# One kernel of eight layers: in the third attention, key and value weights of two neighbouring groups share one 256-column product

**Profile.** One profiled execution on the slowest core, in us unless ns is written; L12 is line 12 of the kernel. 1 busy time (PEld: TensorE's weight loads), 2 busy tenths in 40 slices (PEclk: granted clock), 3 DMA queues, 4 the chain that ended last, 5 costly groups with the idle time before them and its releaser, 6 DMA issues. The chain is left out here.

```text
span 1144.6 us, 18785 instructions
## 1 busy us (share of the span) xinstructions
PE 1017.9 (89%) x6173; PEld 821.7 (72%) x6173; DVE 758.7 (66%) x2019; ACT 632.5 (55%) x1824; POOL 525.5 (46%) x582
## 2 busy tenths in 40 slices
PE   4987998198998878899999999999999999998997
PEld 2473555156687657788888888989899777677785
DVE  3757222276657347878888888787877689677444
ACT  1341443002124436779787878888888745553253
POOL 1341677254555353334545454444443236452453
PEclk9999999599998898889999999999999999998999
DMA  9130798920004863010102010102000034005674
GB/s 389 50 125 14 190 220 216 251 60 1 1 1 162 273 220 130 1 60 1 61 1 61 1 61 2 60 2 61 1 24 2 1 125 131 1 1 193 216 277 158
DMA packets 57264, 108.89 MB, mean 95 GB/s; under 512 B 13840, under 2 KB 35216, under 8 KB 55248
## 3 DMA queue, kind: packets, MB, share of 16 engines
q1 hardware_dynamic: 47920, 89.71, 23.8%
q0 software_dynamic: 9248, 18.00, 6.1%
HBM read 79.19 MB, written 27.42 MB: 93 GB/s over the span
## 5 line engine op out<-in xcount | busy, mean ns | idle before, releaser
L3028 POOL TENSOR_TENSOR a_p<-a_p,a_tot 128x128 f32<-128x128 f32 x64 | 50.9, 814 | 204.2 <-DVE a_tot L2650 204.2
L200 PE MATMUL bank<-a_w_high,a_in 128*128 128x128 f32 (+1 forms) x512 | 124.4, 285 | 9.6 <-DVE a_in L2167 4.7
L200 PE MATMUL bank<-a_w_low,a_in 128*128 128x128 f32 (+1 forms) x512 | 120.8, 282 | 0.0
L200 PEld LDWEIGHTS bank<-a_w_high,a_in 128*128 128x128 f32 x512 | 99.0, 193 | 12.3 <-DVE a_in L2167 4.5
L200 PEld LDWEIGHTS bank<-a_w_low,a_in 128*128 128x128 f32 x512 | 99.3, 194 | 0.0
L209 PE MATMUL bank<-const 128*128 128x128 f32 x433 | 63.9, 311 | 32.6 <-DVE x L1045 20.5
L209 PEld LDWEIGHTS bank<-const 128*128 128x128 f32 x433 | 59.0, 164 | 36.9 <-DVE x L1045 21.3
L2701 DVE TENSOR_REDUCE a_top<-bank 128x2 f32<-128x512 f32 (+1 forms) x96 | 56.8, 600 | 29.7 <-PE bank L2489 18.0
L2863 ACT ACTIVATE a_qn<-bank,a_q_shift,a_q_rstd 128x128 f32<-128x128 f32 x128 | 48.3, 461 | 40.0 <-POOL a_q_shift L262 40.0
L2679 DVE TENSOR_SCALAR a_qn<-bank,a_qk_minus,a_qk_rstd 128x128 f32<-128x128 f32 x192 | 64.0, 402 | 5.5 <-POOL a_qk_rstd L259 2.8
L200 PE MATMUL bank<-a_proj_high,a_catq 128*128 128x256 f32 x256 | 63.9, 288 | 1.0 <-issue 1.0
(11 more groups left out here) (427 smaller groups left out, 3039.5 us busy)
## 6 DMA issues: line engine op xcount, KB each, us to landing
experts<-in_experts SPq DMA_DIRECT2D x49, 384.0 KB, 4.4
f_expert<-in_experts SPq DMA_DIRECT2D x31, 384.0 KB, 5.5
third_shelf<-in_groups SPq DMA_DIRECT2D x8, 1024.0 KB, 6.5
f_got<-f_xs SPq DMA_DIRECT2D x10, 516.0 KB, 8.1
third_shelf<-in_groups SPq DMA_DIRECT2D x8, 512.0 KB, 4.3
f_got<-f_ys SPq DMA_DIRECT2D x8, 512.0 KB, 5.3
f_xs<-blank_zero SPq DMA_DIRECT2D x1, 3999.0 KB, 21.3
l_expert<-in_experts SPq DMA_DIRECT2D x10, 384.0 KB, 6.9
```

Of the source, the lines that this page charges most:

```text
L200: ins = pe.matmul(out, lhs, rhs, start=start and n == 0, stop=stop and n == len(pairs) - 1, skip_group_check=shared)
L3028: g_.tensor_tensor(cross_probs(m, ti), cross_probs(m, ti), over(m.tot[n % 2][:, first:first + HPG], SC), ALU.mult).then_inc(*s["cross_weig ...
```

**Timings so far.**

| what | before |
|---|---|
| time, median of 3 runs (range) | 1147.77 us (1147.11 to 1149.47) |
| span of the profiled execution | 1144.6 us |
| mean granted TensorE clock | 0.960 of full speed |
| TensorE products busy | 1017.9 us, 89% |
| TensorE weight loads busy | 821.7 us, 72% |
| VectorE busy | 758.7 us, 66% |
| ScalarE busy | 632.5 us, 55% |
| GpSimd busy | 525.5 us, 46% |
| projection products of the third attention (high and low weights) | 124.4 + 120.8 us, 512 + 512 instructions |
| idle of TensorE before them, for the rounded inputs | 4.7 us |

**Task.**

```python
xq = fp8(clip(ln_out / in_scale))                     # one in_scale for each of q, k, v, qx
q  = ln(linear(ln_out, wq)).reshape(b, s, g, hpg, d)   # b=4, s=256, g=8 groups, hpg=2 heads, d=128
k  = ln(linear(ln_out, wk)).reshape(b, s, g, d)
v  = linear(ln_out, wv).reshape(b, s, g, d)
core = softmax(q k^T / sqrt(d)) v
qx = ln(linear(ln_out, wqx)).reshape(b, s, g, hpg, d)
kx, vx = split(cond @ w_kv_x)                          # 64 context rows for each batch; kx = ln(kx)
xout = softmax(qx kx^T / sqrt(d)) vx
x += linear(fp8(clip(cat(core, xout) / smooth)), wproj)
```

**Patch.** The weights of a group hold, beside q and qx, no longer its own k and v columns. An even group holds the k columns of itself and the next group, an odd group the v columns of the group before and its own; so one product has 256 columns of one kind (`pair`), and its left operand is the input rounded for that kind. ScalarE copies the 512 columns of a unit out of bank 7 into a store `a2_kv` for use now or four units later, and VectorE takes moments and normalises the keys from there. From unit 4 on, the pair product stands at the start of its round instead of behind the q and qx products. Own scores come before cross scores, the cross weights are turned in bank 7 instead of bank 4, and several waits follow this. The inputs are scaled and rounded in eight jobs in a new order, over rounds 0 to 4, with more staging tiles. At the end of the attention the context values of the fourth one are made once for all batches and moved by two transfers, where before they were made twice over in two parts, with a doubled context (`twice`), which is no longer loaded.

```diff
--- before.py
+++ after.py
...
@@ -2132,17 +2132,26 @@
 N_OWN, N_ALL = HPG * S, HPG * (S + SC)
 TOPS = TPB * HPG
 NAMES2 = ("q", "qx", "k", "v")
-COLS2 = {"q": slice(0, HPG * P), "qx": slice(HPG * P, 2 * HPG * P),
-         "k": slice(2 * HPG * P, (2 * HPG + 1) * P), "v": slice((2 * HPG + 1) * P, (2 * HPG + 2) * P)}
+COLS2 = {"q": slice(0, HPG * P), "qx": slice(HPG * P, 2 * HPG * P), "kv": slice(2 * HPG * P, (2 * HPG + 2) * P)}
+FOLDS2 = tuple(COLS2)
+INPUTS2 = (("q", 0), ("k", 0), ("q", 1), ("q", 2), ("k", 1), ("q", 3), ("v", 0), ("v", 1))
+ROUNDED_AT = {1: (2,), 2: (3, 4), 3: (5, 6), 4: (7,)}
+SCALED_AT = {0: (2, 3), 1: (4, 5), 2: (6, 7)}
+FIRST_EARLY = B
+K_LATER, V_LATER = 2, 2 + B
...
+def input_job(b, name):
+    return INPUTS2.index(("q", b) if name in ("q", "qx") else (name, b // 2))
...
+def pair_name(g):
+    return "v" if g % 2 else "k"
+def kv_places(g, b):
+    return b % 2, (V_LATER if g % 2 else K_LATER) + b
+def key_place(n):
+    g, b = divmod(n, B)
+    return K_LATER + b if g % 2 else b % 2
+def value_place(n):
+    g, b = divmod(n, B)
+    return V_LATER + b if g % 2 else b % 2
+def key_unit(n):
+    return n - B if n // B % 2 else n
+def value_unit(n):
+    return n if n // B % 2 else n + B
+def cross_bank(k, n):
+    return k.bank[7 if n < UNITS - 2 else 4]
+def kv_done(r):
+    return min(r + 1 if r >= FIRST_EARLY else r, UNITS)
...
@@ -2303,7 +2360,7 @@
         m.qn = sb("a2_qn", [P, TPB, 5, P])
         m.qt = [sb(f"a2_qt{n}", [P, 2 * HPG, S]) for n in range(2)]
         m.kt = [sb(f"a2_kt{n}", [P, S]) for n in range(2)]
-        m.vs = [sb(f"a2_vs{n}", [P, TPB, D2]) for n in range(5)]
+        m.kv = sb("a2_kv", [P, 2 + 2 * B, TPB, D2])
         m.kx = [sb(f"a2_kx{n}", [P, CTX]) for n in range(2)]
         m.kxn = sb("a2_kxn", [P, CTX // P, D2])
...
@@ -2392,35 +2455,42 @@
                            [(ctx[:, j, i * P:(i + 1) * P], m.raw_w[:, j, OWN:OWN + P]) for j in range(DC)])
         ins.then_inc(*s["context_k_made"].one())
 
+    def product(n, out, name, cols, ti):
+        g, b = divmod(n, B)
+        on.wait_ge(*s["in_rounded"].at(input_job(b, name) + 1))
+        t = slice((b * TPB + ti) * P, (b * TPB + ti + 1) * P)
+        return products(pe, out, [(m.scaled[:, NAMES2.index(name), j, t], part[:, j, COLS2[cols]]) for j in range(DC)
+                                  for part in m.w[g % 2]], shared=True)
+    def weights_ready(g):
+        on.wait_ge(*s["piece_high"].at(w_piece(g, 1, 1) + 1))
+        on.wait_ge(*s["piece_low"].at(w_piece(g, 1, 1) + 1))
     def project(n):
         g, b = divmod(n, B)
-        on.wait_ge(*s["piece_high"].at(w_piece(g, 1, 1) + 1))
-        on.wait_ge(*s["piece_low"].at(w_piece(g, 1, 1) + 1))
-        def product(out, name, ti):
-            on.wait_ge(*s["in_rounded"].at(input_pair(b, name) + 1))
-            t = slice((b * TPB + ti) * P, (b * TPB + ti + 1) * P)
-            return products(pe, out, [(m.scaled[:, NAMES2.index(name), j, t], part[:, j, COLS2[name]]) for j in range(DC)
-                                      for part in m.w[g % 2]], shared=True)
+        weights_ready(g)
         on.wait_ge(*s["ln_copied"].at(4))
         for ti in range(TPB):
-            on.wait_ge(*(s["own_copied"].at(2 * (n - 2)) if ti == 0 else s["cross_copied"].at(n - 2)))
-            on.wait_ge(*(s["qn_a"].at(n) if ti == 0 else s["qn_v"].at(n)))
-            if ti:
+            if ti == 0:
+                on.wait_ge(*s["own_copied"].at(2 * (n - 2)))
+                on.wait_ge(*s["qn_a"].at(n))
+            else:
+                on.wait_ge(*s["qn_v"].at(n))
                 on.wait_ge(*s["kx_ready"].at((n - 1) // B + 1))
             for a, name in ((0, "q"), (HPG * P, "qx")):
-                ins = product(bank[3 + ti][:, a:a + HPG * P], name, ti)
+                ins = product(n, bank[3 + ti][:, a:a + HPG * P], name, name, ti)
             ins.then_inc(*s["projected"].one())
-        on.wait_ge(*s["powered"].at(3 * (n - 2) + 1))
-        on.wait_ge(*s["qn_v"].at(n))
+    def pair(n):
+        g, b = divmod(n, B)
+        behind = 2 if n < FIRST_EARLY else 3
+        weights_ready(g)
+        on.wait_ge(*s["kv_copied"].at(n))
+        on.wait_ge(*s["powered"].at(3 * (n - behind + 1)))
+        on.wait_ge(*s["cross_copied"].at(n - behind))
         for ti in range(TPB):
-            ins = product(bank[7][:, S + ti * P:S + (ti + 1) * P], "v", ti)
-        for ti in range(TPB):
-            ins = product(bank[7][:, ti * P:(ti + 1) * P], "k", ti)
-        ins.then_inc(*s["projected"].one())
-        if b == B - 1 and g + 1 < G2:
-            group_context(g + 1, n)
+            ins = product(n, bank[7][:, ti * S:(ti + 1) * S], pair_name(g), "kv", ti)
+        ins.then_inc(*s["kv_made"].one())
 
     def wait_for_queries(n):
 
...
-            on.wait_ge(*s["cross_copied"].at(n - 1))
             on.wait_ge(*s["qn_v"].at(n + 1))
             turns(k, [(bank[4][:, i * P:(i + 1) * P], m.kxn[:, i, :]) for i in range(CTX // P)]).then_inc(
                 *s["kn_turned"].one())
@@ -2450,6 +2519,7 @@
         on.wait_ge(*s["own_copied"].at(2 * (n - 2) + 1))
         on.wait_ge(*s["q_ready"].at(3 * n))
         on.wait_ge(*s["kn_copied"].at(g + 1))
+        on.wait_ge(*s["k_normed"].at(n + 1))
         turns(k, [(bank[2][:, ti * P:(ti + 1) * P], m.qn[:, ti, 4, :]) for ti in range(TPB)]).then_inc(
             *s["q_turned"].one())
 
@@ -2459,36 +2529,34 @@
         g, b = divmod(n, B)
         q, kt = m.qt[n % 2], m.kt[n % 2]
         if n == last:
-            on.wait_ge(*s["v_copied"].at(UNITS))
-            on.wait_ge(*s["qn_v"].at(UNITS))
+            on.wait_ge(*s["kv_copied"].at(UNITS))
             on.wait_ge(*s["powered"].at(3 * n))
             pass_time(k, bank[7], 12)
         on.wait_ge(*s["q_ready"].at(3 * (n + 1)))
         if n == 0:
             wait_for_queries(n + 1)
         on.wait_ge(*s["kx_ready"].at(g + 1))
-        on.wait_ge(*s["v_copied"].at(min(n + 2, UNITS)))
-        on.wait_ge(*s["qn_v"].at(min(n + 2, UNITS)))
-        on.wait_ge(*s["powered"].at(3 * (n - 1) + 1))
+        for ti in range(TPB):
+            if ti == 0:
+                on.wait_ge(*s["kn_copied"].at(1))
+                on.wait_ge(*s["tern_scaled"].at(1))
+                on.wait_ge(*s["acc_added"].at(n - 3 if n == last else n - 2))
+            else:
+                on.wait_ge(*s["vx_copied"].at(min((n + 2) // B + 1, G2)))
+            on.wait_ge(*s["powered"].at(3 * (n - 1) + ti + 1))
+            for h in range(HPG):
+                ins = pe.matmul(bank[5 + ti][:, h * S:(h + 1) * S], q[:, h, ti * P:(ti + 1) * P], kt[:], start=True,
+                                stop=True)
+            ins.then_inc(*s["own_scored"].one())
+        on.wait_ge(*s["kv_copied"].at(kv_done(n + 2)))
+        on.wait_ge(*s["cross_copied"].at(min(n, last - 1)))
+        on.wait_ge(*s["powered"].at(3 * n))
         for ti in range(TPB):
             for h in range(HPG):
                 a = (ti * HPG + h) * SC
                 ins = pe.matmul(bank[7][:, a:a + SC], q[:, HPG + h, ti * P:(ti + 1) * P],
                                 m.kx[g % 2][:, b * SC:(b + 1) * SC], start=True, stop=True)
         ins.then_inc(*s["cross_scored"].one())
-        for ti in range(TPB):
-            if ti == 0:
-                on.wait_ge(*s["kn_copied"].at(1))
-                on.wait_ge(*s["tern_scaled"].at(1))
-                on.wait_ge(*s["acc_added"].at(n - 3 if n == last else n - 2))
-                on.wait_ge(*s["powered"].at(3 * (n - 1) + 2))
-            else:
-                on.wait_ge(*s["powered"].at(3 * n))
-                on.wait_ge(*s["vx_copied"].at(min((n + 2) // B + 1, G2)))
-            for h in range(HPG):
-                ins = pe.matmul(bank[5 + ti][:, h * S:(h + 1) * S], q[:, h, ti * P:(ti + 1) * P], kt[:], start=True,
-                                stop=True)
-            ins.then_inc(*s["own_scored"].one())
 
     def flip(n):
         if n == 0:
@@ -2508,20 +2576,21 @@
                       for h in range(HPG) for c in range(TPB)]).then_inc(*s["own_turned"].one())
             if n == 0 and ti == 0:
                 pass_time(k, bank[5], 15)
-            on.wait_ge(*s["qn_v"].at(min(n + 3, UNITS)))
+            on.wait_ge(*s["kv_copied"].at(kv_done(n + 3)))
+            on.wait_ge(*s["powered"].at(3 * (n + 1)))
             on.wait_ge(*s["cross_copied"].at(n))
-            on.wait_ge(*s["kx_ready"].at(min((n + 1) // B + 1, G2)))
-            turns(k, [(bank[4][:, ti * P:(ti + 1) * P], m.probs[:, ti, N_OWN:N_ALL])]).then_inc(
+            on.wait_ge(*s["qn_v"].at(UNITS if n >= UNITS - 2 else 0))
+            turns(k, [(cross_bank(k, n)[:, S + ti * P:S + (ti + 1) * P], m.probs[:, ti, N_OWN:N_ALL])]).then_inc(
                 *s["cross_turned"].one())
 
     def values(n):
         g, b = divmod(n, B)
-        on.wait_ge(*s["v_copied"].at(n + 1))
+        on.wait_ge(*s["kv_copied"].at(value_unit(n) + 1))
         on.wait_ge(*s["own_copied"].at(2 * (n + 1)))
         for h in range(HPG):
```

(151 more changed lines are left out.)

85 lines of the change are left out of this document (40 added, 45 removed).

**Effect.** The edit saved 1.4% of the run time.

| what | before | after |
|---|---|---|
| time, median (range) | 1148.24 us (1147.11 to 1149.47, 4 runs) | 1132.52 us (1129.93 to 1134.44, 4 runs) |
| ratio, 95% interval | | 0.9864 (0.9845 to 0.9884) |
| span of the profiled execution (its time) | 1144.6 us | 1129.6 us (1130.92) |
| TensorE products busy | 1017.9 us | 982.0 us, 5905 instructions for 6173 |
| VectorE, ScalarE busy | 758.7, 632.5 us | 761.2, 636.0 us |

The change takes 15.7 us off.

A forecast was written before the change was run, and what follows sets the result against it. The prediction took TensorE to set the pace of the third attention, busy 234.07 of 240 us. Its sum was 1147.8 - 25 (fewer instructions) + 5 (new waits) - 1 (rounding) = 1126.8 us, given as 1126.5, range 1119 to 1137.

The forecast's parts named there:

- The mechanism: Third attention: TensorE sets the pace, so eight 256-column products replacing sixteen 128-column ones shorten each round by 0.79 us.
- The price: k and v products of 32 units: 1.74 us less 8 x 0.119, that is 0.79 us a unit, 25 us in all.
- a step of the forecast: Third attention: what TensorE no longer issues shortens each round, as long as the other engines keep up.
- a gain of 1 us for the rounding spread out: Rounding of the inputs: spreading it may give back 1 of the 4.7 us that TensorE waits for rounded inputs.
- The 5 us taken off for new waits: 0.3 us for each of 16 units, for value products awaiting ScalarE's copy and cross scores awaiting the turned cross weights' copy.
- the main reason: Even groups: TensorE's value products wait for a ScalarE copy that stands behind the weighing of the round before.
- a wait of 1.0 us in each round: Bank 7 ties pair product, ScalarE's copy, cross turns and cross scores into one serial loop: 1154 us; slower had chance 0.05.
- counted as even: End of the attention: neither gain nor loss counted.

**Why the prediction held, and which terms were off.**

The forecast was 1126.5 us, 21.3 less than the 1147.8 it started from, in a range from 1119 to 1137; the kernel took 1132.5, 15.7 less than before. The mechanism held, under a condition that the forecast did not see. That the number came so near owes something to luck: a miss of 6.6 us in the opening was partly made up by 3.2 us in the middle rounds. A round is here the distance between the first value products of neighbouring units in TensorE's timeline; the 27 middle rounds lie between unit 0 and unit 27 of the 32, the opening ahead of unit 0.

**The cause of the gain: eight wide instructions for sixteen narrow ones, in an order that lets TensorE use it.** The forecast priced a projection product at 0.109 us with 128 columns and 0.119 with 256, so 0.79 us a unit and 25 us in all. That a product costs its place and not its columns is shown: with the pair products cut to half their columns, the 27 middle rounds took 356.2 us for 356.3. The price was high: the new order with two narrow products for each wide one took 1149.3 us, 18.2 more than the change beside it, and its 27 middle rounds 16.0 us more (372.3 for 356.3), 0.59 us each. Against the kernel before, these rounds of the change are 19.5 us shorter (375.8 to 356.3), 0.72 us each, order and product together. The Trainium skill, "TensorE: Matmul & The Clock Gate", section "Back-to-back issue gap", says that the spacing of products in a stream with weight loads is set by both instructions. The trace fits this, with 0.109 us at 128 columns and 0.119 at 256, each product with its own load of 128 columns: the columns of the product alone do not set it. The page's own figure at 128 columns, about 81 ns, is lower than the 109 ns that the sixteen products of 128 columns average here.

**What the forecast took for granted and was not so: that TensorE alone bound the kernel before.** It read 234.07 us busy of 240. But a product is shown with 0.28 us while the next can start 0.11 us behind it, so by estimate up to 0.17 us of waiting between two of them does not show. With eight instructions a unit left out of the kernel before, which at 0.109 us are 28 us, the time fell by only 6.3. TensorE waited 19.7 us for the normalised queries, and VectorE 16.6 us (from 560 to 860 us) for the turned cross weights, as it did before: a ring, in which VectorE normalises, TensorE turns and scores, and VectorE copies and takes maxima, each behind the other. Signalling the queries two instructions earlier (four of six normalised) loosened it: TensorE's waits for the queries fell to 3.4 us and the same kernel went from 1139.9 to 1130.2 us. So a step of the forecast, what TensorE no longer issues shortens each round, holds only where the ring does not bind. Of the old order with fewer instructions (0.9936), the new with the old products (1.0026) and both (0.9864), only both pays; but the old order with fewer instructions and the cut signal came to 0.9848 as well. What fewer instructions need is thus a loosened ring, and not all of the new order. The Trainium skill, "Perfetto Trace Analysis", section "Identifying the Most-Contended Engine", warns that the busy time of products is no good measure, since they are pipelined. The trace agrees: 97.5% busy from 620 to 860 us and only 6.3 us to be had from 28 us of instructions. Which of the kernel's differences does how much of this is only partly settled: turning the cross weights in bank 4 again cost 3.3 us. The cut signal was tried in the old order alone, with eight narrow products left out; with the wide product in the old order it was not, nor with all sixteen products, nor was it taken out of the changed kernel.

**The opening was mis-sized, by 6.6 us.** The forecast gave it a gain of 1 us for the rounding spread out, and 2.2 of its 25 us lie there as well: sixteen narrow products in each of four rounds (7.0 us) against eight wide ones for each of five units (4.8 us). It lost 3.4: the values of unit 0 begin at 504.6 us instead of 501.2, and the part of this that lies in the attention, 3.2 us, is the same in a second trace. The wait for rounded inputs stayed at 4.7 us, and since bank 7 is now needed whole, TensorE waits 6.8 us for a copy that stands behind two rounding jobs on VectorE, and 5.0 us for the last powers of unit 0. With the rounding put behind the row maxima on VectorE these values begin at 497.6 us, the next ones 16.9 us later for 13.8, and the kernel takes 1124.6.

**The 5 us taken off for new waits were about right, and the main reason too.** In the 27 middle rounds, the copy of the key and value pair behind the weighing on ScalarE cost 5.0 us, found by putting it ahead of the weighing: 351.3 for 356.3 us, 1125.3 us in all. Yet these rounds gave 19.5 us, where 27 x 0.79 less the 5 us would be 16.3: something in the new order gave about 3 us that the forecast did not count. The waits of 7.4 us for the normalised queries, which the kernel before had and the changed one has not, are of that size; the run with bank 4 brought back 3.9 us of them and cost 3.3, but no run shows the whole. The cross scores' wait for the turned cross weights was seen too, and its price, had the own scores not been put ahead of the cross scores, was 36 us: with cross scores first the change took 1168.5 us. The forecast did not price that swap. It named a wait of 1.0 us in each round as the way to a slower kernel; that is what the swap prevents, for without it TensorE waits 36.5 us in 30 waits for that copy.

**The end was counted as even, and lost 2.7 us in the profiled execution, by the clock.** Behind the attention the code is the same. In the fourth attention the granted clock was 0.58 in one stretch of 5 us of the changed kernel and 1.00 in the same work before, with 30 and 43 instructions in it. A second trace of the changed kernel has the same (0.57), and none of nine edited forms of it with the same code there, whose part behind the attention took 207.1 to 209.9 us for 210.7 and 211.2. It came with this kernel twice, then, but what brings it on stays open. Medians of the changed kernel in two measurements were 1132.5 and 1131.1 us, its single runs 1128.4 to 1134.4.

Sum by these stretches of TensorE's timeline: +3.39 - 19.50 - 1.33 - 0.23 + 2.67 = -15.0 us, the difference of the two spans (opening, 27 middle rounds, the last four, the part up to the feed-forward mark, the rest). The forecast comes to -3.2, -16.3, -1.7 and nothing for the last two.

**What to carry to other kernels.**

An engine that is 97% busy with pipelined work can still be one half of a ring; leave some of its instructions out in one run before counting on the price of an instruction. When the ring is found, look first at where signals are raised and what stands ahead of a short copy in an in-order queue: a signal two instructions earlier gave 10 us once instructions had been left out, and two reorderings of this change, of two to five lines each, took it from 1131 to 1133 us down to 1118.8 us (0.9764 of the kernel before). When a bank comes to be shared by two stages, put independent work between them, as the own scores are here.

**What the runs showed of the hardware.**

- Projection products with 128 and 256 columns cost 0.109 and 0.119 us each at the full granted clock, one weight load each; with the columns of eight products a round halved, 27 rounds took 356.2 us for 356.3.
- A copy of 512 columns out of a bank took ScalarE 647 ns, one of 256 columns 394 ns, so the wide one is cheaper per column.
- The same instructions after the same idle time (3.62 us busy of 5) were granted a clock of 1.00 in the kernel before and in eleven edited kernels, and 0.58 and 0.57 in the two traces of the changed kernel. Their part behind the attention took 210.7 and 211.2 us, that of the others 207.1 to 209.9.
